# Last half of a router in another order, with row addresses permuted only for the outputs

**Profiler page.** The page is one execution under the profiler, slowest core; times in us unless marked ns, Lnnn a source line. Parts: engine busy times, 40 slices in busy tenths (PEclk is TensorE's granted clock), DMA queues, the critical chain, the costliest instruction groups (busy, mean ns, idle before and its releaser), DMA issues.

```text
span 441.5 us, 7578 instructions
## 1 busy us (share of the span) xinstructions
PE 392.9 (89%) x2050; PEld 272.3 (62%) x2050; DVE 244.3 (55%) x1115; ACT 127.0 (29%) x340; POOL 126.3 (29%) x134
## 2 busy tenths in 40 slices
PE   2999999999999999999998976799999999989500
PEld 1444444544545545445486854799999999989500
DVE  4770176274472571763779769444444444776622
ACT  1000210210301202103131331365666666645300
POOL 2000000002764042060062433000000067777773
PEclk9999999999999999999999979899999999999955
DMA  8999999999999888788740895599899999999932
GB/s 316 400 398 422 422 427 426 425 427 427 405 334 332 287 300 311 278 318 299 274 154 15 263 396 190 170 311 293 288 316 304 303 393 402 402 395 396 317 97 59
DMA packets 51933, 140.09 MB, mean 317 GB/s; under 512 B 6977, under 2 KB 15682, under 8 KB 42690
## 3 DMA queue, kind: packets, MB, share of 16 engines
q1 hardware_dynamic: 38306, 114.08, 69.9%
q10 hardware_dynamic: 9504, 17.31, 11.0%
q0 software_dynamic: 4096, 8.40, 5.5%
HBM read 116.16 MB, written 23.59 MB: 317 GB/s over the span
## 4 chain that ended last, share of the span: by engine, by line
PE 79%; DMA 9%; DVE 5%; POOL 3%; issue 2%; POOLq 0%; SPq 0%; ACTq 0%; ACT 0%; DVEq 0%
PE acc L718 38%; PE bank L849 12%; PE bank L859 11%; PE acc L726 7%; PE acc L803 3%; PE bank L842 3%; DMA adj_sb<-w_experts 3%; POOL adj_sb L331 2%; DMA wb<-w_experts 2%; PE bank L747 2%; DMA adj_sb<-adj_t 2%; PE bank L735 2%; PE bank L741 1%; DMA expert_rows<-z_sb 1%; DMA xb<-dispatched_rows 1%
## 5 line engine op out<-in xcount | busy, mean ns | idle before, releaser
L718 PE MATMUL acc<-adj_sb,z_sb 128*128 128x512 f32 x384 | 169.8, 595 | 0.6 <-DVE wc L487 0.6
L321 POOL DMA_INDIRECT dispatched_rows<-rows_sb,slot_of x64 | 62.8, 981 | 208.9 <-DMA dispatched_rows<-zeros 104.7
L718 PEld LDWEIGHTS acc<-adj_sb,z_sb 128*128 128x128 f32 x384 | 71.0, 190 | 80.6 <-issue 80.6
L331 POOL DMA_INDIRECT adj_sb<-expert_rows,slot_of x64 | 61.3, 958 | 100.2 <-DMA expert_rows<-z_sb 80.9
L690 DVE COPY z_sb<-bank 128x128 f32<-128x128 f32 x128 | 37.3, 291 | 58.6 <-PE bank L859 58.2
L412 ACT ACTIVATE hid_t<-bank,adj_sb 128x128 f32<-128x128 f32 x120 | 37.5, 363 | 26.2 <-PE bank L849 25.8
L672 DVE COPY xb_t<-bank 128x128 f32<-128x128 f32 x128 | 35.9, 281 | 5.0 <-PE bank L842 4.7
L849 PE MATMUL bank<-xb_t,adj_sb 128*128 128x128 f32 x240 | 37.4, 278 | 1.4 <-DMA adj_sb<-w_experts 1.2
L842 PE MATMUL bank<-cst,xb 128*128 128x128 f32 x128 | 35.3, 276 | 3.3 <-DMA xb<-dispatched_rows 3.3
L726 PE MATMUL acc<-adj_sb,z_sb 128*128 128x512 f32 x64 | 29.9, 630 | 8.5 <-DMA adj_sb<-adj_t 8.5
L859 PE MATMUL bank<-adj_sb,hid_t 128*128 128x128 f32 x240 | 37.0, 276 | 0.0
(11 more groups left out here) (126 smaller groups left out, 446.9 us busy)
## 6 DMA issues: line engine op xcount, KB each, us to landing
adj_sb<-adj_t SPq DMA_DIRECT2D x56, 1024.0 KB, 11.5
adj_sb<-w_experts SPq DMA_DIRECT2D x60, 257.0 KB, 5.7
wb<-w_experts SPq DMA_DIRECT2D x44, 257.0 KB, 4.9
xb<-dispatched_rows ACTq DMA_DIRECT2D x33, 256.0 KB
expert_rows<-z_sb ACTq DMA_DIRECT2D x33, 256.0 KB
dispatched_rows<-zeros SPq DMA_DIRECT2D x8, 1024.0 KB, 18.9
adj_sb<-adj_tail SPq DMA_DIRECT2D x8, 1024.0 KB, 4.7
zeros<-w_experts SPq DMA_DIRECT2D x12, 257.0 KB, 7.3
```

Source lines behind the costliest of these rows:

```text
L321: pool.indirect_dma_start(out=rows_dram[:, :], out_offset=bass.IndirectOffsetOnAxis(ap=slot_of[:, k, t:t + 1], axis=0), in_=rows_sb[:, t, ...
L331: pool.indirect_dma_start(out=pairs_sb[:, k, t, :], out_offset=None, in_=y_dram[0:written * QUAD * P, :], in_offset=bass.IndirectOffsetOnA ...
L718: last = pe.matmul(bank_acc[:, :], z_sb[:, c, :], adj_sb[:, s, i, :], start=(c == 0), stop=(c == TILES - 1))
```

**Timings so far.**

| | us |
|---|---|
| time, median of 3 runs | 442.31 (440.37 to 442.32) |
| profiled execution, its own time | 443.38 |
| its span in the trace | 441.5 |
| PE busy | 392.9 (89%) |
| DVE busy | 244.3 (55%) |
| POOL busy | 126.3 (29%) |

**Computes.**

```python
x = x + adj @ (layernorm(x) @ W.T + b)          # adj 4096 x 4096
xf = layernorm(x)
top, idx = top_k(xf @ Wr + br, 2)               # 64 experts
combine = scatter(softmax(top), idx)            # 4096 x 64
out = sum over e of combine[:, e] * (relu(xf @ W1[e] + b1[e]) @ W2[e] + b2[e])   # 128 -> 256 -> 128
x = x + out
```

**Change tried.** Four things change. The route is split into pieces (`add_up`, `choose`, `find_slots`, `find_experts`, `weigh`, `move_on`), which run in the old order in the loop over whole chunks, and in another order for the last two pieces. Before, a row's slot number was permuted at once to the place where the row lies in HBM (four rows of one partition side by side); now rows are dispatched to their plain slot, and the permuted place is worked out once for all tiles, for the gathers alone. The row loads therefore read pieces of 512 B in place of 2 KB, and the first load reads only the one block of its four that holds rows. The bias product multiplies 64 rows by 128 columns eight times, where it multiplied 128 rows by 256 columns four times with zeros in half of `b2_sb`; on TensorE the last rank count now stands ahead of the second `turn_combine`.

```diff
-        b2_sb = sb("b2_sb", [2 * E, 2, D])
+        b2_sb = sb("b2_sb", [2 * E, D])
...
+            pool.wait_ge(places_ready, 1)
             for t in range(TILES):
...
-                        in_offset=bass.IndirectOffsetOnAxis(ap=slot_of[:, k, t:t + 1], axis=0)).then_inc(pairs_in[t], 16)
+                        in_offset=bass.IndirectOffsetOnAxis(ap=place_of[:, k * TILES + t:k * TILES + t + 1], axis=0)).then_inc(pairs_in[t], 16)
...
-            rows_v = rows_dram.ap().rearrange("(l p u) c -> l p u c", u=QUAD, p=P)
+            rows_v = rows_dram.ap().rearrange("(l u p) c -> l p u c", u=QUAD, p=P)
             AHEAD = QUADS - 1
+
+            def load_first(u):
+                act.dma_start(xb[:, 0, u, :], rows_v[0, :, u, :]).then_inc(xb_in[0], 16)
...
-            for load in range(AHEAD):
+            load_first(FIRST)
+            for load in range(1, AHEAD):
                 load_rows(load, load)
...
-                rstep(dve.tensor_tensor(slot_i[:, kq], slot_a[:, kq], slot_b[:, kq], ALU.add))
-                after()
-                dve.tensor_scalar(slot_p[:, kq], slot_i[:, kq], P - 1, 2, ALU.bitwise_and, ALU.logical_shift_left)
-                rstep(dve.tensor_scalar(slot_u[:, kq], slot_i[:, kq], 7, QUAD - 1, ALU.logical_shift_right, ALU.bitwise_and))
-                rstep(dve.tensor_scalar(slot_i[:, kq], slot_i[:, kq], (1 << 15) - QUAD * P, None, ALU.bitwise_and))
-                after()
-                rstep(dve.tensor_tensor(slot_p[:, kq], slot_p[:, kq], slot_u[:, kq], ALU.bitwise_or))
-                after()
-                dve.tensor_tensor(slot_of[:, :, bass.ds(first, tiles)], slot_p[:, kq].rearrange("p (k q) -> p k q", k=K),
-                                  slot_i[:, kq].rearrange("p (k q) -> p k q", k=K), ALU.bitwise_or).then_inc(slots_ready, 1)
+                    dve.tensor_tensor(slot_of[:, :, ts], slot_a[:, kq].rearrange("p (k q) -> p k q", k=K),
+                                      slot_b[:, kq].rearrange("p (k q) -> p k q", k=K), ALU.add).then_inc(slots_ready, 1)
...
+            up_7()
+            know_experts(1, 0, TURN)
+            choose_7()
+            slots_7()
+            weigh_7()
+            up_8()
+            move_7()
+            experts_7()
+            choose_8()
+            slots_8()
+            experts_8()
+            weigh_8()
+
+            flat = slot_of[:, :, :].rearrange("p k t -> p (k t)")
+            dve.wait_ge(slots_ready, CHUNKS)
+            dve.tensor_scalar(place_p[:, :], flat, P - 1, 2, ALU.bitwise_and, ALU.logical_shift_left)
+            dve.tensor_scalar(place_u[:, :], flat, 7, QUAD - 1, ALU.logical_shift_right, ALU.bitwise_and)
+            rstep(dve.tensor_scalar(place_i[:, :], flat, (1 << 15) - QUAD * P, None, ALU.bitwise_and))
...
-                kept = x_sb[:, c * TPC + half * TAIL:c * TPC + (half + 1) * TAIL, :]
+                pair = x_sb[:, c // 2 * 2 * TPC:(c // 2 + 1) * 2 * TPC, :].rearrange("p (h q) d -> p h q d", q=2)
+                kept = pair[:, half * TAIL:(half + 1) * TAIL, c % 2, :]
...
-                    at = h % 2
-                    last = pe.matmul(bias_banks[p][h // 2][:, 2 * at * D:2 * (at + 1) * D], combine_t[:, p, h * P:(h + 1) * P],
-                                     b2_sb[:, :, :].rearrange("p h d -> p (h d)"), start=True, stop=True)
+                    for q in range(2):
+                        eq = slice(q * E, (q + 1) * E)
+                        last = pe.matmul(bias_banks[p][q][:, h * D:(h + 1) * D], combine_t[eq, p, h * P:(h + 1) * P],
+                                         b2_sb[eq, :], start=True, stop=True)
...
             bias_pair(0)
+            count_ranks(CHUNKS - 1, TAIL)
             turn_combine(1)
-            count_ranks(CHUNKS - 1, TAIL)
             bias_pair(1)
             turn_combine(2)
+            pe.wait_ge(slots_ready, CHUNKS)
+            bias_pair(2)
             turn_experts(CHUNKS)
-            bias_pair(2)
             turn_combine(3)
             bias_pair(3)
```

More of the change, by code:

```diff
@@ L24 @@
 EPS = 1e-5
-R_STEPS = 41
-EXPERTS_STEP = 30
+R_STEPS = 36
 TILES = N // P
@@ L145, in gnn_moe @@
         slot_of = sb("slot_of", [P, K, TILES], U32)
-        slot_i = sb("slot_i", [P, K * TPC], U32)
-        slot_p = sb("slot_p", [P, K * TPC], U32)
-        slot_u = sb("slot_u", [P, K * TPC], U32)
+        place_of = sb("place_of", [P, K * TILES], U32)
+        place_i = sb("place_i", [P, K * TILES], U32)
+        place_p = sb("place_p", [P, K * TILES], U32)
+        place_u = sb("place_u", [P, K * TILES], U32)
         upto = sb("upto", [P, E])
@@ L208, in gnn_moe @@
         adj_used = sem("adj_used")
-        b2_zeroed, zeros_set, rows_zeroed = sem("b2_zeroed"), sem("zeros_set"), sem("rows_zeroed")
+        zeros_set, rows_zeroed = sem("zeros_set"), sem("rows_zeroed")
         h_step, h_var, h_sqrt, z_ready = sem("h_step"), sem("h_var"), sem("h_sqrt"), sem("z_ready")
@@ L219, in gnn_moe @@
         bias_added, rows_ready, slots_ready = sem("bias_added"), sem("rows_ready"), sem("slots_ready")
-        dispatched = sem("dispatched")
-        experts_turned, experts_known = sem("experts_turned"), sem("experts_known")
+        dispatched, places_ready = sem("dispatched"), sem("places_ready")
+        experts_found, experts_turned, experts_known = sem("experts_found"), sem("experts_turned"), sem("experts_known")
         xb_in = [sem(f"xb_in{s}") for s in range(QUADS)]
@@ L461, in small_work @@
             def small_work():
-                for t in (shift, zero_e, expert_of, left, base):
+                for t in (shift, zero_e, left, base):
                     dve.memset(t[:, :], 0.0)
@@ L499, in k_tiles, with rstep @@
                 return t[:, 0:K * tiles, :].rearrange("p (k q) e -> p k q e", k=K)
[L501 to L508, removed]
+            done = [0]
+            def rstep(ins):
+                done[0] += 1
+                ins.then_inc(r_step, 1)
+                return done[0]
@@ L510, in after, with pieces @@
+            def pieces(j, first, tiles):
+                looped = not isinstance(j, int)
+                qs, kq, ts = slice(0, tiles), slice(0, K * tiles), bass.ds(first, tiles)
+                start = R_STEPS * j if looped else 0
                 def after(n=None):
-                    dve.wait_ge(r_step, R_STEPS * j + (n or done[0]))
+                    dve.wait_ge(r_step, start + (n or done[0]))
                 def carry_wait():
-                    if not isinstance(j, int):
+                    if looped:
@@ L517, in carry_wait @@
                         dve.tensor_copy(spare[0:1, 0:1], cst[0:1, 0:1])
-                dve.wait_ge(agg_back, j + 1)
-                rstep(dve.tensor_tensor(x1[:, qs, :], agg_ps[:, 0:tiles * D].rearrange("p (q d) -> p q d", d=D),
-                                        x_sb[:, bass.ds(first, tiles), :], ALU.add))
-                after()
[L523 to L526, removed]
@@ L599, in route_chunk @@
-                dve.tensor_tensor(slot_of[:, :, bass.ds(first, tiles)], slot_p[:, kq].rearrange("p (k q) -> p k q", k=K),
-                                  slot_i[:, kq].rearrange("p (k q) -> p k q", k=K), ALU.bitwise_or).then_inc(slots_ready, 1)
-                rstep(dve.tensor_scalar(le[:, :], ends[:, :], block_start, 0.0, ALU.is_le, ALU.add, accum_out=le_n[:, :]))
-                after()
-                rstep(dve.scalar_tensor_tensor(le_m[:, :], le_n[:, :], float(E), le_n[:, :], ALU.is_lt, ALU.mult))
@@ L606, in route_chunk @@
-                after()
-                rstep(dve.tensor_tensor(expert_of[:, :], expert_of[:, :], le_m[:, :], ALU.add))
-                assert done[0] == EXPERTS_STEP, done[0]
-                dve.wait_ge(ex_ready, j + 1)
-                rstep(dve.tensor_scalar_add(exp1[:, qs], ex[:, qs], 1.0))
-                after()
-                rstep(dve.reciprocal(gates[:, 0, bass.ds(first, tiles)], exp1[:, qs]))
-                after()
-                rstep(dve.tensor_tensor(gates[:, 1, bass.ds(first, tiles)], ex[:, qs], gates[:, 0, bass.ds(first, tiles)], ALU.mult))
@@ L616, in route_chunk @@
-                after()
-                for k in range(K):
-                    last = dve.tensor_tensor(weighted[:, k * tiles:(k + 1) * tiles, :], onehot[:, k * tiles:(k + 1) * tiles, :],
-                                             by_tile(gates[:, k, bass.ds(first, tiles)], tiles), ALU.mult)
-                rstep(last)
-                after()
-                dve.tensor_tensor(combine[:, bass.ds(first, tiles), :], weighted[:, 0:tiles, :], weighted[:, tiles:K * tiles, :],
-                                  ALU.add).then_inc(combine_ready, 1)
@@ L624, in route_chunk @@
-                if last_piece:
-                    return
-                rstep(dve.scalar_tensor_tensor(opened[:, :], added[:, :], 0.0, shift_d[:, :], ALU.is_gt, ALU.mult))
-                rstep(dve.tensor_copy(upto[:, :], upto_n[:, :]))
-                rstep(dve.tensor_copy(over[:, :], over_n[:, :]))
```

(157 more changed lines are left out.)

18 lines of the change are left out of this document (3 added, 15 removed).

**Predicted.** The prediction took the end as the first gather plus about 80 us, with the first gather set by the first row load. Its terms summed to 4.35 us off 442.31, giving 438.0 us, between 435.6 and 440.2.

**Outcome.** New time over old: 0.9936, so faster.

| | before | after |
|---|---|---|
| time, median of 12 runs each, us | 441.82 (439.69 to 442.41) | 438.74 (437.55 to 440.22) |
| ratio, 95% interval | | 0.9936 (0.992 to 0.9952) |
| profiled execution, its own time and span, us | 443.38, 441.5 | 438.45, 436.6 |

The kernel became faster by 0.64%, which is 2.8 us of 441.82 (2.1 to 3.5 by the interval, which is 0.48% to 0.8%).

What follows compares the result with a forecast made beforehand.

Steps and rivals of the forecast that it cites:

- What bounds the end: Gathers on POOL: the end is the first gather plus about 80 us; the first gather follows the first row load.
- The permutation off the chain: Last pieces of the route: slots no longer permuted; adjacency ends 0.75 us earlier, and the last slot comes another 0.74 sooner.
- x1 sooner: Last piece: DVE sums x1 before weighing and moving on, sparing TensorE 1.7 of its 1.76 us wait.
- combine turn behind the count: TensorE, last piece: the combine turn of 0.85 us goes behind the last rank count, worth 0.85 us.
- The 64-row bias products: Bias products on TensorE: they stream as many columns as before, so nothing was counted for them.
- First load of one block: First row load, 2.96 us: one block of four lands sooner, but block 1 needs the next load; 0.3 us.
- The way to the other side: Expert stage: 512 B row loads starve TensorE of weights before the 65th block; an 8 us stall gives 446; slower 0.06.

**Why the prediction was right, and its sum 0.9 us too large.**

The kernel became faster because the last rank count, from which the last rows get their slots, came 2.97 us sooner behind the end of the adjacency products (7.21 us in place of 10.18), and the permutation of rows left the chain twice (0.75 and 0.74 us). The last scatter then ran into weight loads that were still in flight, which took 1.09 us back.

- **What bounds the end.** The forecast said that the end is the first gather plus a fixed 80 us, and that the first gather follows the first row load. Shown: the gathers took 81.3 us from the first to the last start before and 81.6 after, and from the second expert block to the first gather it was 74.62 us and 74.30. The gain up to the second block, 3.49 us, therefore arrives at the end of these traces whole; the timed difference is 2.8 us (2.1 to 3.5).
- **The permutation off the chain, 0.75 + 0.74 us forecast.** Right to the hundredth: with the permutation alone put back into the changed kernel, the adjacency ended 0.75 us later and the last slot 0.74.
- **x1 sooner 1.7, combine turn behind the count 0.85: 2.55 forecast, 2.97 measured.** The forecast let DVE add up the last x1 (a node's row plus its graph product) before the bookkeeping of the piece ahead, and TensorE count ranks before it turns the next combine weights. With this order alone added to the kernel before, the count came 2.97 us sooner and the kernel was faster by 1.7 us (ratio 0.9962, 0.9938 to 0.9985). The total is near by luck, since neither size reached the count as forecast. x1 came 1.67 us sooner (1.18 us behind the copy of the last aggregate in place of 2.85), but `chosen`, the picked experts that the count multiplies, only 1.06: the bookkeeping now lies between x1 and its logits, which start 3.23 us behind x1 in place of 2.62. The count then followed `chosen` after 0.72 us in place of 2.63, which is 1.91 where 0.85 was forecast. What was missed there is the first bias pair (the products of two chunks' combine weights with `b2`): before, it ran at the lower TensorE clock after a wait of 1.76 us for x1, took 3.78 us, and outlasted `chosen`. With x1 sooner the same 128-row products lie in a wait anyway and run at the higher clock in 2.00 us.
- **The 64-row bias products, nothing forecast, as they stream as many columns.** Two of them ran at the same time, so a pair took about half as long. The count lost nothing with 128 rows put back in the changed kernel (the count after 7.20 us against 7.21), but it came 1.23 us sooner with the 64-row products added alone to the kernel before. Order and halved products remove the same wait, so their worths don't add. With only the old order put back into the changed kernel, the count came only 0.64 us later, and a quicker landing of the scatter (2.25 us in place of 3.33) made up for it.
- **The missing term: the last scatter's landing, -1.09 us.** The forecast carried a gain on DVE through to the row load as if the DMA engines were free. Before, the first 32 weight loads had left them by 270 us, as the last scatter began. In the changed kernel the scatter's last part starts 3.72 us sooner behind the last aggregate's copy, and the weight loads start 1.24 us later against that copy, as the new order hands the expert numbers over behind the next sum; no run moved that hand-over alone, so its share is open. The scatter is issued from 263.9 us on, into full engines (DMA share 1.05 until 268 us), and the row load issues 3.33 us behind its last start, in place of 2.24. With 16 of the 514 weight columns loaded for blocks 16 to 31 it was 2.25 again, and the second block came 1.15 us sooner. The Trainium skill says under "DMA: Bandwidth & Descriptors", section "Queues, rings and completion order", that each DMA engine takes turns between the queues that have work for it. The traces agree in so far as a scatter on a queue of its own lost 1.09 us to loads on another; they don't show the turns themselves.
- **First load of one block, 0.3 forecast, 0.11 measured.** From the issue to the second block's transposition it was 3.43 us before and 3.32 after, since block 1 waits for the next load.
- **The sum by measured terms:** 0.75 + 2.97 + 0.74 - 1.09 + 0.11 = 3.48, against 3.49 between the traces and 4.35 forecast (its terms as named add to 4.34). The forecast time came nearer to 438.74 than the sum to its measure, in part by luck: the 442.31 us from which it started proved 0.5 too high, and the 0.42 us that the order gave beyond its forecast paid for part of the landing's 1.09.
- **The way to the other side, row loads in 512 B pieces that starve TensorE of weights before the 65th block.** No such stall of 8 us came: the longest waits of TensorE in the expert stage hold 1.4 us for expert weights before and none after. The queue of row loads and stores took 11.9% of the engines' span in place of 11.0%, and TensorE waited 7.9 us in place of 3.3 for row loads. With 2 KB pieces put back the waits fell to 3.2 us and the stretch from the second block to the first gather was no shorter (74.55 against 74.30). A cost below 1 us isn't excluded, as this stretch differs by as much among the traces, and why the waits cost nothing is open.

Open: the medians of the timed runs can't order the variants within 2 us, since the adjacency stage alone moves by as much from run to run; what each part is worth rests on single traces, whose matching steps up to the last scatter agree within 0.02 us.

**What to carry to other kernels.**

Before terms are added, ask of each pair whether they remove the same wait: here the order alone gave all of 2.97 us and the halved products 1.23, and, with both in, taking out the order cost 0.64 us of the count and taking out the halved products nothing. Follow a gain past the engine where it arises to the next resource: a scatter that starts 3.7 us sooner met transfers that were through before. And a product's price depends on the clock that it finds: behind a wait of 1.76 us the bias pair took 3.78 us at the lower clock, without that wait 2.00 at the higher, so the wait and the price belong in one term.

**What the runs showed of the hardware.**

- Two products of 64 rows, in the two halves of the rows and into different PSUM banks, ran at the same time: their records start 0.01 us apart, and a bias pair took 1.16 us against 2.00 with 128 rows at the higher clock, 2.09 against 3.78 at the lower one. The Trainium skill says this under "TensorEngine Tiling (Array Packing)", section "Tiling Modes": row tiles of 64 can load weights and multiply in parallel; the trace agrees.
- Waits of TensorE and its clock did not go together one to one. In the changed kernel TensorE waited 2.11 us for `chosen`, and the granted clock was 0.50 (1.2 GHz) from 261 to 276 us. With 128-row bias products put back it waited 1.28 us, and the clock was 0.50 from 262 to 264 us and 1.00 (2.4 GHz) from 266 to 274. With the new order alone in the kernel before it also waited 1.28 us, and the clock stayed at 1.00 from 256 to 272 us. So the longest wait went with the longest stretch at the lower clock, but equal waits had different clocks, and what made the difference isn't shown. The later bias pairs of the changed kernel took 2.08 us in place of the 1.16 at the higher clock, off the chain.
